# A three-part channel mix and a rearranged front in an eight-core RWKV block with cross-attention

## The edit

It has these parts.

- Channel mix: the products with `fWr` and `fWv` become three fp32r products each. ScalarE writes the high part of weight and input, VectorE the low part (`ffn_weight_high`, `ffn_weight_low`, `ffn_input_high`, `ffn_input_low`). `fWk` stays fp32.
- Front: `lora` of tiles 2 and 3 is formed without `sx`: ScalarE scales xn by 1 - maa_x, VectorE adds maa_x times the row before. Their `sx` is computed behind. The first-row fix of tiles 1 to 3 is one instruction.
- The gate group's low-rank products (`hidden_gate`) of tiles 1 to 3 go behind the other groups' products, those of tiles 2 and 3 behind the first `low_rank_four`.
- Loads: both halves of the context (`ctok`) and Wv are issued ahead of the two decay weights and the gate's second low-rank weight.
- Tasks: another order and other places of the ScalarE copies, other cuts of the key pieces; the eight `keep_multiplying` products (of the identity, for nothing else) ahead of `later` are gone.
- The rows of ones of `q_rows` come by a DMA, issued once `fWv`'s product is done, in place of a GpSimd memset. The mask is loaded later and laid elsewhere. Some semaphores are merged.

```diff
@@ -112,7 +112,8 @@
 
 N_EARLY = 6
 N_ASIDE = 4
-N_SOONER = 3
+N_SOONER = 2
+LORA_BY_TWO = (2, 3)
 
 PAIR = 2
 NPAIR = D0 // PAIR
@@ -123,10 +124,10 @@
 NRS = 6
 
 
-TASKS = [("bonus", 0), ("decay", 0), ("values", 0), ("decay", 1), ("later", 0), ("total", 0), ("bonus", 1),
-         ("later", 1), ("bonus", 2), ("bonus", 3), ("values", 1), ("keys", 0), ("keys", 1), ("gate", 0), ("gate", 1),
-         ("gate", 2), ("state", 0), ("gate", 3), ("rows", 0), ("rows", 1), ("rows", 2), ("rows", 3), ("rows", 4),
-         ("rows", 5), ("rows", 6), ("rows", 7), ("carried", 0), ("carried", 1)]
+TASKS = [("bonus", 0), ("decay", 0), ("decay", 1), ("later", 0), ("bonus", 1), ("later", 1), ("bonus", 2),
+         ("total", 0), ("values", 0), ("values", 1), ("keys", 0), ("keys", 1), ("gate", 0), ("gate", 1),
+         ("bonus", 3), ("gate", 2), ("state", 0), ("gate", 3), ("rows", 0), ("rows", 1), ("rows", 2), ("rows", 3),
+         ("rows", 4), ("rows", 5), ("rows", 6), ("rows", 7), ("carried", 0), ("carried", 1)]
 PLACE = {task: i for i, task in enumerate(TASKS)}
 PIECES = {"decay": (1, 2), "bonus": (1, 1), "later": (2, 2), "values": (ET, 2), "gate": (ET, 1), "rows": (ET, 1.5), "keys": (ET, 2),
           "total": (1, 3), "state": (ET, 1)}
...
@@ -196,12 +197,16 @@
 
 
 
+FFN = ["fWr", "fWv"]
+SPLIT_ORDER = ["Wv2", "Wk2"] + FFN
+
+
 PAIRED, AHEAD = 2, 2
 N_SCORE = G * NS
 N_FIRST = NS + 6
...
 
     SLOTS = [["Wv2", "fWk"], ["Wk", "fWr"], ["Wr", "Wk2"], ["Wv"], ["Wg", "Wq2"], ["Wo", "fWv", "Wo2"]]
     W = {n: at(f"w_{n}", pS + SLOT * s, [P, ET, E]) for s, names in enumerate(SLOTS) for n in names}
-    W_high = {n: at(f"high_{n}", pS + SLOT * s, [P, ET, E], F32R) for n, s in (("Wv2", 5), ("Wk2", 3))}
-    W_low = {n: at(f"low_{n}", pS + SLOT * s, [P, ET, E], F32R) for n, s in (("Wv2", 0), ("Wk2", 2))}
+    W_high = {n: at(f"high_{n}", pS + SLOT * s, [P, ET, E], F32R) for n, s in (("Wv2", 5), ("Wk2", 3), ("fWv", 0))}
+    W_high["fWr"] = at("high_fWr", places["maa1"], [P, ET, E], F32R)
...
@@ -474,13 +486,13 @@
         load(edge[:], a["edge"], vec_loaded)
         load(w_maa1[:], a["maa_w1"].rearrange("(t p) n -> p t n", p=P), maa1_loaded)
         load(maa2[:], a["maa_w2"], maa2_loaded)
-        load(maa2g[:], a["maa_w2g"], maa2_loaded)
-        load(w_dec1[:], a["decay_w1"].rearrange("(t p) n -> p t n", p=P), dec_loaded)
-        load(w_dec2[:], a["decay_w2"], dec_loaded)
         for h in (1, 0):
             tiles = slice(h * XT, (h + 1) * XT)
             load(ctok[:, tiles, :], a["ctok"][:, tiles, :], c_loaded[h])
         load_weight("Wv")
+        load(w_dec1[:], a["decay_w1"].rearrange("(t p) n -> p t n", p=P), dec_loaded)
+        load(maa2g[:], a["maa_w2g"], dec_loaded)
+        load(w_dec2[:], a["decay_w2"], dec_loaded)
         load_weight("Wk")
         load_weight("Wr")
         for h in range(HALF):
...
             spread_chunk(i)
         sp.wait_ge(c_rows_moved, 16)
         load(x2[:], a["xT"], x_own_loaded)
-        sp.wait_ge(lr_gate_filled, 1)
-        load(mask8[:], a["mask"], x_own_loaded)
+        sp.wait_ge(low_filled, ET + 1)
...
@@ -520,6 +531,7 @@
             spread_chunk(i)
         sp.wait_ge(pk_filled, 2)
         load_weight("fWr")
+        load(mask8[:], a["mask"], x_own_loaded)
         for i in (12, 13, 14, 15):
...
@@ -663,13 +675,11 @@
         pool.memset(k_rows[1][MASK_ROW:NR].bitcast(F32), -1.0).then_inc(rows_set, 1)
         pool.wait_ge(gated, ET)
         pool.memset(k_rows[2][MASK_ROW:NR].bitcast(F32), -1.0).then_inc(rows_set, 1)
-        pool.wait_ge(fr_filled, ET // 2)
-        pool.memset(q_rows[MASK_ROW:NR].bitcast(F32), 1.0).then_inc(rows_set, 1)
 
         pool.wait_ge(key_filled, N_KEYS)
         pool.memset(k_rows[3][MASK_ROW:NR].bitcast(F32), -1.0).then_inc(rows_set, 1)
 
-        pool.wait_ge(rows_set, G + 1)
+        pool.wait_ge(rows_set, G)
 
         for g in range(G):
             for kt in range(1, N_ACC[g]):
...
@@ -706,6 +716,9 @@
             act.wait_ge(x_turned, t + 1)
             act.activation(xn[:, t, 1:L + 1], bank[:, t, :], ACT.Identity, scale=v("ln1_w", t),
                            bias=v("ln1_b", t)).then_inc(normed, 1)
+        for n, t in enumerate(LORA_BY_TWO):
+            act.wait_ge(first_fixed, 3)
+            act.activation(lora[:, t, :], xn[:, t, 1:L + 1], ACT.Copy, scale=maa_rest[:, t:t + 1]).then_inc(normed, 1)
         act.preload_act_table(ACT.Tanh)
         first = KT - N_ASIDE
 
@@ -720,23 +733,24 @@
             sum_context(n)
         act.wait_ge(hidden_filled, 1)
         act.activation(hid[:], bank[:, HIDDEN, :], ACT.Tanh).then_inc(hidden_ready, 1)
+        for n in range(N_SOONER, N_ASIDE):
+            sum_context(n)
+        act.wait_ge(c_summed, N_ASIDE)
+        act.activation(c_back[:], c_stats[:, first:KT, 0], ACT.Copy, scale=-E ** -0.5).then_inc(c_summed, 1)
+
+        def square_context(n):
+            act.wait_ge(c_summed, N_ASIDE + n + 1)
+            act.activation(c_work[:, 1, :], ctok[:, first + n, :], ACT.Square, scale=E ** -0.5, bias=c_back[:, n:n + 1],
+                           accum_out=c_stats[:, first + n, 1:2]).then_inc(c_summed, 1)
+
+        square_context(0)
         act.wait_ge(hidden_filled, 2)
         act.activation(hid_g[:], bank[:, HIDDEN_G, 0:OWN], ACT.Tanh).then_inc(hidden_ready, 1)
         act.activation(tg[:], vec[:, V_GATE:V_GATE + 1], ACT.Tanh).then_inc(hidden_ready, 1)
-
-
-        for n in range(N_SOONER, N_ASIDE):
-            sum_context(n)
-        act.wait_ge(c_summed, N_ASIDE)
-        act.activation(c_back[:], c_stats[:, first:KT, 0], ACT.Copy, scale=-E ** -0.5).then_inc(c_centred, 1)
-        act.wait_ge(c_centred, 1)
         act.preload_act_table_set(LOG_EXP)
-        for n in range(N_ASIDE):
-            if n >= 1:
-                act.wait_ge(c_centred, n + 1)
-            act.activation(c_work[:, 1, :], ctok[:, first + n, :], ACT.Square, scale=E ** -0.5, bias=c_back[:, n:n + 1],
-                           accum_out=c_stats[:, first + n, 1:2]).then_inc(c_centred, 1)
-        act.wait_ge(c_centred, 1 + N_ASIDE)
+        for n in range(1, N_ASIDE):
+            square_context(n)
+        act.wait_ge(c_summed, 2 * N_ASIDE + 1)
         act.wait_ge(measured, XT + first)
         act.activation(c_stats[:, :, 1], c_stats[:, :, 1], ACT.Ln, bias=eps_c[:]).then_inc(logged, 1)
         act.wait_ge(logged, C_LN)
@@ -765,10 +779,10 @@
...
@@ -853,6 +867,17 @@
 
         act.preload_act_table_set(LOG_EXP)
 
+        def ffn_weight_high(n, t):
+
+            act.wait_ge(*weight_loaded(n))
+            act.activation(W_high[n][:, t, :], W[n][:, t, :], ACT.Copy).then_inc(w_high_made, 1)
+
+        def ffn_input_high(n, t, of):
+
+            act.activation(x_high[n][:, t, :], of[:, t, :], ACT.Copy).then_inc(x_high_made, 1)
+
+        for t in range(ET):
+            ffn_weight_high("fWr", t)
         act.wait_ge(st_ready, NU)
         key_parts(0, 0)
         for m in range(ET):
@@ -877,14 +902,22 @@
         for m in range(ET):
             act.wait_ge(scaled, ET + m + 1)
             act.activation(xn2[:, m, :], xc2[:, m, :], ACT.Identity, scale=v("ln2_w", m), bias=v("ln2_b", m)).then_inc(normed, 1)
+        key_parts(1, 1)
         act.preload_act_table(ACT.Tanh)
-        key_parts(1, 1)
+        act.wait_ge(xkr_ready, 2 * ET)
+        for t in range(ET):
+            ffn_input_high("fWr", t, xr)
         key_parts(2, 0)
         key_parts(2, 1)
-        act.wait_ge(xr_ready, ET)
         for m in range(ET):
             act.wait_ge(fk_filled, m + 1)
             act.activation(kk[:, m, :], bank[:, m, 0:Q], ACT.Relu).then_inc(relu_ready, 1)
+        ffn_weight_high("fWv", 0)
+        for t in range(ET):
+            act.wait_ge(kk_ready, t + 1)
+            ffn_input_high("fWv", t, kk)
+            if t < ET - 1:
+                ffn_weight_high("fWv", t + 1)
         for n in range(ET // 2):
             act.wait_ge(fr_filled, n + 1)
             act.activation(rr[:, 2 * n:2 * n + 2, :].rearrange("p m q -> p (m q)"), bank[:, 4 + n, :], ACT.Tanh,
@@ -897,11 +930,14 @@
         def lay_query(g, j):
 
             act.wait_ge(query_high, g + 1)
-            act.wait_ge(rows_set, Q_ONES)
+            act.wait_ge(fv_filled, ET)
             for n in range(2):
                 act.activation(q_rows[QUAD * n:QUAD * (n + 1), g, j, :],
                                q_part[QUAD * j:QUAD * (j + 1), 0, g, :].bitcast(F32), ACT.Copy).then_inc(query_copied, 1)
 
+        act.wait_ge(fv_filled, ET)
+        act.dma_start(q_rows[MASK_ROW:NR].bitcast(F32).rearrange("r g j (n p) -> r (g j n) p", p=P),
+                      ones[0:NR - MASK_ROW, :].unsqueeze(1).to_broadcast([NR - MASK_ROW, G * GH * QT, P])).then_inc(q_ones_set, 16)
         query_high_part(0)
         for j in range(GH):
             lay_query(0, j)
@@ -949,24 +985,46 @@
 
 
         for i in range(XT):
+            if i == 2:
+                normalise_x(0)
+                normalise_x(1)
             dve.wait_ge(x_loaded[i], 16)
```

(156 more changed lines are left out.)

19 lines of the change are left out of this document (9 added, 10 removed).

## The program it belongs to

```python
xn = ln(x)                                   # x is (4, 512, 512)
sx = token_shift(xn)                         # row before, minus row
xxx = tanh((xn + sx * maa_x) @ maa_w1)       # low-rank hidden, 5 groups of 32
xxx = matmul(xxx, maa_w2)                    # key, decay, value, receptance, gate
x5 = xn + sx * (maa_stack + xxx)
w = exp(-exp(time_decay + tanh(x5[1] @ decay_w1) @ decay_w2))
r, k, v = x5[3] @ Wr.T, x5[0] @ Wk.T, x5[2] @ Wv.T
g = silu(x5[4] @ Wg.T)
att = recurrence(r, k, v, w, faaaa)          # state update a + w * s, a step for each token
x = x + (groupnorm(att) * g) @ Wo.T
xn2 = ln(x); sx2 = token_shift(xn2)
xk = xn2 + sx2 * ffn_maa_k
xr = xn2 + sx2 * ffn_maa_r
rr = sigmoid(xr @ ffn_Wr.T)                  # the channel mix
kk = square(relu(xk @ ffn_Wk.T))
x = x + rr * (kk @ ffn_Wv.T)
# then cross-attention, 16 heads of 32, on the context of 1024 rows
a = layernorm(ctx) * ln_gamma + ln_beta
Q, K, V = x @ Wq.T, a @ Wk.T, a @ Wv.T
out = softmax(Q K^T * scale, mask) V
x = x + tanh(gate) * (out @ Wo.T)
```

## Baseline

| | |
|---|---|
| time, median of 3 runs | 269.92 us (269.84 to 270.2) |
| the profiled execution's own time | 269.73 us |
| its span, the slowest core (core 5) | 267.9 us |
| spans of the eight cores | 265.9 to 267.9 us |
| TensorE (matmul) busy | 244.3 us, 91% |
| VectorE busy | 205.1 us, 77% |
| GpSimd busy | 130.4 us, 49% |
| ScalarE busy | 115.2 us, 43% |
| mean granted TensorE clock | 0.998 to 1.000 |

### One profiled run, no edit

The page is one execution under the profiler, slowest core; times in us unless marked ns, Lnnn a source line. Parts: engine busy times, 40 slices in busy tenths (PEclk is TensorE's granted clock), DMA queues, the critical chain, the costliest instruction groups (busy, mean ns, idle before and its releaser), DMA issues.

```text
span 267.9 us, 4071 instructions; the slowest of 8 cores (265.9 to 267.9 us)
## 1 busy us (share of the span) xinstructions
PE 244.3 (91%) x1478; PEld 168.3 (63%) x1478; DVE 205.1 (77%) x356; ACT 115.2 (43%) x211; POOL 130.4 (49%) x96
## 2 busy tenths in 40 slices
PE   0698998999999999999999899997988999998995
PEld 0554657885534777676568688884745555665663
DVE  2597897899799999898563786049889786879873
ACT  2377404595640812413350453107416455557540
POOL 1000541068797999999654000310017979688000
PEclk9999999999999999999999999999999999999999
DMA  6999996299998484200840786684036600000002
GB/s 129 260 300 330 301 292 189 79 265 333 245 273 214 108 246 130 78 2 0 313 157 2 191 204 137 143 199 158 0 79 139 141 2 0 3 0 2 2 2 78
DMA packets 17380, 38.35 MB, mean 143 GB/s; under 512 B 2782, under 2 KB 4735, under 8 KB 16976
## 3 DMA queue, kind: packets, MB, share of 16 engines
q1 hardware_dynamic: 16768, 36.51, 49.5%
q10 hardware_dynamic: 592, 1.59, 1.9%
HBM read 29.87 MB, written 1.06 MB: 115 GB/s over the span
## 4 chain that ended last, share of the span: by engine, by line
PE 72%; DVE 10%; DMA 4%; issue 3%; SPq 3%; ACT 2%; POOL 2%; POOLq 1%; ACTq 1%; DVEq 0%
PE bank L1286 16%; PE bank L1405 6%; PE bank L1648 5%; PE bank L1297 5%; PE bank L1406 5%; PE bank L1407 5%; DMA ctok<-in_ctok 4%; PE bank L1671 3%; PE bank L1418 3%; PE bank L1691 3%; SPq L465 3%; DVE mx L1206 3%; PE bank L1493 3%; PE bank L1714 3%; PE bank L1482 3%
## 5 line engine op out<-in xcount | busy, mean ns | idle before, releaser
L1206 DVE TENSOR_REDUCE mx<-bank 128x1 f32<-128x512 f32 x64 | 41.8, 685 | 8.5 <-PE bank L1648 7.7
L933 ACT ACTIVATE pt<-bank 128x1024 f32<-128x1024 f32 x32 | 31.5, 1024 | 25.0 <-PE bank L1671 24.2
L1054 DVE TENSOR_TENSOR_SCAN st<-bank,kv 128x256 f32<-128x256 f32 x64 | 40.3, 673 | 2.0 <-POOL rs L653 2.0
L653 POOL TENSOR_TENSOR rs<-st,r_sb 128x514 f32<-128x514 f32 x32 | 37.9, 1193 | 3.5 <-DVE st L1054 1.8
L1648 PE MATMUL bank<-k_rows,q_rows 97*128 97x512 f32 x64 | 26.6, 446 | 6.1 <-DVE mx L1206 3.4
L684 POOL TENSOR_TENSOR acc<-acc,pt 128x1024 f32<-128x1024 f32 x12 | 29.0, 2416 | 2.3 <-ACT pt L933 1.5
L1044 DVE TENSOR_TENSOR kv<-vb,bank 128x512 f32<-128x512 f32 x32 | 21.7, 682 | 3.4 <-DMA vb<-v_rows 1.3
L1648 PEld LDWEIGHTS bank<-k_rows,q_rows 97*128 97x128 f32 x64 | 11.5, 187 | 17.3 <-issue 8.9
L1671 PE MATMUL bank<-q_rows,k_rows 98*128 98x256 f32 x128 | 18.8, 288 | 1.2 <-ACT pt L933 0.8
L1671 PEld LDWEIGHTS bank<-q_rows,k_rows 98*128 98x128 f32 x128 | 17.3, 190 | 2.9 <-ACT pt L933 1.4
L589 POOL TENSOR_TENSOR mix_value<-mix_value,xn 128x512 f32<-128x512 f32 x3 | 3.5, 1150 | 30.1 <-DVE mix_recept L993 30.1
(11 more groups left out here) (216 smaller groups left out, 544.3 us busy)
## 6 DMA issues: line engine op xcount, KB each, us to landing
vb<-v_rows SPq DMA_DIRECT2D x16, 512.0 KB, 9.3
k_rows<-k_part SPq DMA_DIRECT2D x48, 128.0 KB
ctok<-in_ctok SPq DMA_DIRECT2D x2, 1024.0 KB, 10.4
w_Wv<-in_Wv SPq DMA_DIRECT2D x2, 1024.0 KB, 14.6
w_Wk<-in_Wk SPq DMA_DIRECT2D x2, 1024.0 KB, 16.2
c<-in_cT SPq DMA_DIRECT2D x2, 1024.0 KB, 17.0
w_Wo<-in_Wo SPq DMA_DIRECT2D x2, 1024.0 KB, 6.5
w_Wr<-in_Wr SPq DMA_DIRECT2D x1, 1024.0 KB, 18.8
```

The costliest lines, as they stand in the source:

```text
L653: pool.tensor_tensor(rs[:, u % NRS], st[:, u % 2], r_sb[:, u // NPAIR, :].unsqueeze(1).to_broadcast([P, PAIR, OWN]), ALU.mult).then_inc(rs ...
L933: act.activation(pt[step % NPT][:].rearrange("p (e j) q -> p e (j q)", e=2), bank[:, e:e + 2, :], ACT.Exp, scale=SCALE).then_inc(exp_done, 1)
L1054: ins = dve.tensor_tensor_scan(st[:, u % 2, i, 1:OWN], bank[:, WPS + m // 2, m % 2 * KV:(m % 2 + 1) * KV], kv[:, u % 2, i, :], 0.0, ALU.mu ...
L1206: dve.reduce_max(mx[:, g % 2, i % HALF, n:n + 1], bank[:, tile % 2, :], AX.X).then_inc(scores_read, 1)
```

## Expected

TensorE was taken to bound the kernel where the change acts, the end following from the attention's start. Savings of 1.8 + 0.8 + 2.3 = 4.9 us, less 0.3 us for the ones, gave 265.3 us, range 263.0 to 268.6 us.

## Timing with the edit

Faster: a run takes 0.58% less time than it did.

The changed kernel took 268.84 us (median of 7 executions, 266.38 to 269.4); the kernel before, on the same chip, 269.83 us (269.1 to 270.2). The ratio is 0.9942, 95% interval 0.9919 to 0.9965: faster by about half a per cent, a fifth of what was forecast, and outside the range on its upper side. The profiled execution took 266.66 us, so it is one of the better ones.

A forecast was written before the change was run, and what follows sets the result against it.

The forecast's parts named there:

- front: Before VectorE's mixes: two lora tiles lose their subtraction and the context is issued earlier, so the mixes start about 1.8 us sooner.
- middle: On the attention's chain: identity products taking 1.79 us vanish; 0.8 us counted, since scans and row sums also set a pace.
- channel mix: Products with fWr and fWv: fp32r in place of fp32 saves 2.7 us, less 0.4 us for splits, counted as 2.3 us.
- late DMA: Ahead of the first scores: the DMA of ones, issued only after fWv's products, costs 0.3 us.
- The price of 0.12 us for an fp32r product of 256 columns: Channel mix: price read from the attention, 8 products in 0.95 us, so 48 take 5.7 us.
- The 0.4 us taken off for the splits: Channel mix: splitting fWv and kk behind kk ends near 170.5 us, just as fWr's products end; 0.4 us taken off.
- The other side as named: Attention's start and scans: splits delay key parts, new task order starves scans, giving 271 us; chance of slower 0.08.

## Afterwards

### Why the prediction went wrong

The forecast was 265.3 us (263.0 to 268.6), a gain of 4.6 us by the terms front 1.8, middle 0.8 and channel mix 2.3, less 0.3 for a late DMA. The kernel took 268.84 us against 269.83 us: the direction was right, the size nearly five times too large.

**The main cause: TensorE's clock.** The change took out eight products of the identity matrix, which did no work, and moved the tasks at the start of the recurrence so that TensorE waits there once or twice, for 0.8 us and for up to 2.5 us. In the profiled execution the granted clock of one core then fell from 1.00 (2.4 GHz) to 0.50 (1.2 GHz) for 3.4 us; in six of seven executions one to three cores have a mean clock of 0.994 or less, and one of them was the slowest. A core with a mean clock near 0.985 took 4 us more than its neighbours, and the slowest core sets the time: the typical core gained 3 to 4 us, the time 1.0 us. Taking the eight products alone out of the kernel before made it slower, 274.85 us against 270.72 us (ratio 1.0129, interval 1.0066 to 1.0191), with the mean clock below 0.995 on 12 of 32 cores where the kernel before has 6 of 288. With both waits of the changed kernel filled with such products, 2 of 80 cores fell, against 8 of 56 of the changed kernel (on another chip). The Trainium skill describes such a fall (TensorE: Matmul & The Clock Gate, "HAM oscillation — how this bites in real kernels"): a matmul stream that waits for DMAs between bursts drops back to half rate. This case's traces agree in the drop, 0.50 behind the waits; the waits here are for ScalarE and GpSimd, and short. Which core falls is not set by the wait alone: in the profile of the changed kernel core 4 fell after a wait of 0.8 us, and six cores with 1.3 to 3.3 us of waits in that stretch did not. Over all profiles, 1 of 25 cores with under 1 us of waits fell and 5 of 8 with over 3 us. What exactly decides it stays open.

**The step that failed first: "the products of the identity vanish, I count 0.8 us".** They were read as 1.79 us of work on the chain, and TensorE as busy there without a gap; so it was on the slowest core, but four of the other seven waited 0.3 to 0.9 us some 6 us ahead of them. On the chain they were the visible part of a wait that would have been there without them: alone taken out of the kernel before, cores whose clock held took 81.8 us from the first scan to the product with Wo, as with them. In the changed order this stretch was 1.0 us shorter, and 0.8 us came back when the products were restored, so the term's size came out right for a core with a full clock, though the reason given for it did not. Its price, a clock that is no longer held, was not in the sum, nor among the ways in which the time could come out higher: it was put at nothing, and it took 2.2 to 2.5 us of the median.

**Front: 1.8 us were forecast, 0.3 us arrived.** This is the largest term that was mis-sized. Half was lost in reading: the times were those of the slowest core, where VectorE waited 1.7 us for the context and started its mixes at 24.6 us; the median core waited 0.9 us and started them at 22.85 us. The median gain at the mixes was 0.9 us. The rest was lost behind, since the scans start only once the context is scaled, and that waits for a DMA that stores the statistics and one that broadcasts them. First, ScalarE reached its tanh 1.0 us sooner but had another sum over the context behind it, so from the tanh to the store it took 7.85 us instead of 7.2 us on every core, and the store was issued at 27.5 us instead of 27.8 us (medians). No run takes this sum out again. Then the two DMAs took 15.6 us together where they had taken 15.2 us. The first scaling started at 43.1 us instead of 43.3 us, and the first scan at 55.8 us instead of 56.1 us. With 1 MB of loads (Wr) moved behind the others the scaling started at 44.1 us, against 44.2 us with Wr ahead of them on the same chip; held back until the statistics were stored, so that it ran beside the broadcast, at 43.65 us. How much of the two DMAs' time is the loads around them stays open. The profile before already showed VectorE idle there for 1.3 to 3.3 us. A gain in front of such a wait is not a gain at its end.

**Channel mix: 2.3 us forecast, 2.8 us measured**, 2.5 of them by the three-part products (with plain fp32 in both, 39.7 us from Wo's product to the last sum instead of 37.2). The price of 0.12 us for an fp32r product of 256 columns held: 48 in 5.9 us. The 0.4 us taken off for the splits were not needed: ScalarE and VectorE had the low parts ready when TensorE asked.

**The late DMA of ones: 0.3 us forecast, 0.5 us measured** (3.4 to 3.9 us from the last sum to the first maximum). It is issued behind the last fWv product, and on six of eight cores it is what the first score waits for.

**The other side as named** (the splits delay the keys, or the scans starve, 271 us) did not come.

So the sum of a core with a full clock comes to 0.3 + 1.0 + 2.8 - 0.5 = 3.6 us instead of 4.6: 1.5 us are missing in the front and 0.2 us with the ones, and the middle and the channel mix gave 0.7 us more. The executions in which no core's clock fell far (266.38 and 266.66 us, 3.2 to 3.5 us below the kernel before) show about that. The other 2.2 to 2.5 us up to 268.84 us are put down to the falls of the clock, as the slowest core of each of those five executions is a fallen one.

### What to carry to other kernels

Ask of every product that does no work what it holds up: before one is taken out of a busy stretch, look at what TensorE would wait for in its place, and at the granted clock of all cores, not of one. On many cores the time is that of the unluckiest, so a wait that lets the clock fall on one core in eight costs nearly every execution; read span and clock of each core in each execution before believing a median. A fill is paid in full where TensorE has no slack, here 5.7 us for waits of 0.8 to 3.3 us: from the first scan to the product with Wo it took 83.4 to 84.9 us instead of 80.8 us. The cure would be an order of tasks without the wait, which wasn't tried here. And a gain ahead of a DMA round trip has to be followed to its landing.

### What the runs showed of the hardware

- The clock fell after waits much shorter than the stretch for which it stayed down: 0.8 us of idle time, then half rate for about 3.4 us (core 4 of the changed kernel); with 3.1 us without a product, half rate for about 10 us (core 4 with Wr held back).
- It could fall late: on the first of these cores 6 us after the wait, while TensorE was busy again. With the eight products alone taken out of the kernel before, it fell on core 2 as the wait ended.
- A store of 8 KB took 6.8 to 10.1 us over all profiles, and its broadcast of 1 MB another 5.3 to 10.5 us. Most of the store's time the core's DMA engines were near 100% busy with loads (0.9 to 1.1 of their time in most stretches of 2 us up to 34 us). In the broadcast's time they were not: on core 1 of the kernel before they were 9% busy from 40 to 42 us, and the broadcast landed at 43.3 us.
- The Trainium skill (DMA: Bandwidth & Descriptors, "Anatomy of one DMA", for DMAs issued by GpSimd) puts most of a fixed cost of about 2 us on the confirmation of the write; it says under "Latency and other measured facts" that this cost is smaller under a lighter load of the memory. In this case the store of 8 KB took over three times that figure; how much of it is queueing behind the bulk loads no run here separates.
